# Attention and a depthwise convolution: crossed taps in freed score banks, six taps on TensorE for two pairs, all orders rewritten

**Profile.** How to read it: one execution, slowest core, us unless ns; L and a number is a source line. 1 busy time by engine, 2 the same in 40 slices (tenths; PEclk the granted TensorE clock), 3 DMA queues, 4 the chain that set the end, 5 groups by cost and what they waited for, 6 DMA issues and landing times.

```text
span 33.9 us, 624 instructions
## 1 busy us (share of the span) xinstructions
PE 23.9 (70%) x207; PEld 14.6 (43%) x207; DVE 21.5 (63%) x51; ACT 18.0 (53%) x56; POOL 14.1 (42%) x32
## 2 busy tenths in 40 slices
PE   0599999532599999958899999979488962900000
PEld 0233152330599978434666448645426502400000
DVE  0300000698966107999846999999999799997000
ACT  0098004997979940999599998652600035080000
POOL 3994490000037550099190599492558000073000
PEclk9999999999955559999999999999999999999995
DMA  0079500000000000000000000000003130000440
GB/s 0 0 171 352 203 0 0 0 0 0 0 0 0 0 0 0 0 0 0 0 19 0 0 0 0 0 0 0 0 0 134 38 138 0 0 0 0 163 153 2
DMA packets 1090, 1.16 MB, mean 34 GB/s; under 512 B 256, under 2 KB 832, under 8 KB 1088
## 3 DMA queue, kind: packets, MB, share of 16 engines
q1 hardware_dynamic: 864, 1.05, 9.1%
q10 hardware_dynamic: 224, 0.09, 1.1%
HBM read 0.62 MB, written 0.52 MB: 34 GB/s over the span
## 4 chain that ended last, share of the span: by engine, by line
DVE 40%; PE 38%; POOL 5%; issue 5%; ACT 2%
DVE acc L309 18%; PE bank L417 10%; PE bank L478 9%; PE bank L455 6%; DVE neg_max L280 6%; POOL weights L177 5%; PE bank L395 5%; PE bank L428 5%; DVE y L296 4%; DVE flipped L289 3%; DVE acc L316 3%; PE bank L441 2%; ACT masked L209 2%; DVE split L275 1%; DVE result L322 1%
## 5 line engine op out<-in xcount | busy, mean ns | idle before, releaser
L177 POOL TENSOR_SCALAR weights<-expd,inv_sum 128x256 f32<-128x256 f32 x16 | 8.2, 527 | 9.8 <-DVE inv_sum L285 9.8
L229 ACT ACTIVATE expd<-bank,neg_max 128x256 f32<-128x256 f32 x16 | 7.5, 484 | 1.7 <-DVE neg_max L280 1.7
L280 DVE TENSOR_REDUCE neg_max<-bank 128x2 f32<-128x512 f32 x8 | 5.3, 681 | 2.4 <-PE bank L428 2.2
L309 DVE SCALAR_TENSOR_TENSOR acc<-y,pa,acc 128x256 f32<-128x256 f32 x12 | 5.9, 523 | 0.0
L275 DVE SCALAR_TENSOR_TENSOR split<-bank,pa,masked 128x256 fp32r<-128x256 f32 x4 | 1.9, 481 | 5.1 <-ACT masked L209 5.0
L441 PE MATMUL bank<-ident,weights 128*128 128x128 f32 x32 | 4.7, 282 | 0.5 <-POOL weights L177 0.2
L470 PE MATMUL bank<-y,tap_diag 64*64 64x256 f32 x32 | 4.4, 387 | 1.0 <-ACT uncrossed L240 1.0
L183 POOL TENSOR_TENSOR result<-uncrossed,acc 128x256 f32<-128x256 f32 x3 | 2.5, 840 | 5.2 <-DVE acc L316 5.2
L455 PE MATMUL bank<-flipped,values 128*64 128x256 f32 x32 | 4.1, 387 | 0.7 <-DVE acc L316 0.7
L471 PE MATMUL bank<-y,tap_diag 64*64 64x256 f32 x32 | 4.3, 388 | 0.0
L441 PEld LDWEIGHTS bank<-ident,weights 128*128 128x128 f32 x32 | 3.4, 141 | 2.1 <-POOL weights L177 2.0
(11 more groups left out here) (31 smaller groups left out, 24.9 us busy)
## 6 DMA issues: line engine op xcount, KB each, us to landing
xc<-x SPq DMA_DIRECT2D x2, 256.0 KB, 2.9
out<-result SPq DMA_DIRECT2D x4, 128.0 KB, 1.9
pb<-pack_b ACTq DMA_DIRECT2D x1, 48.2 KB, 3.3
pa<-pack_a ACTq DMA_DIRECT2D x1, 40.5 KB, 2.9
```

Source lines behind the costliest of these rows:

```text
L177: nc.gpsimd.tensor_scalar(weights[:, i, h, :], expd[:, i, h, :], inv_sum[:, i, h:h + 1], 1.0, ALU.mult, ALU.mult).then_inc(weights_set, 1)
L229: last = nc.scalar.activation(expd[:, i, h, :], score_bank[i % 3][:, N * h:N * h + N], ACT.Exp, bias=neg_max[:, i, h:h + 1], accum_out=row ...
L280: nc.vector.tensor_reduce(neg_max[:, i, :], score_bank[i % 3][:].rearrange("p (h m) -> p h m", h=HALF), AX_X, ALU.max, negate=True).then_i ...
L309: nc.vector.scalar_tensor_tensor(acc[:, j], tap_view(j, t), pa[:, TAP + t:TAP + t + 1], acc[:, j] if n else tap_view(j, CENTRE), ALU.mult, ...
```

**Starting point.**

| | us |
|---|---|
| time, median of 3 (lowest, highest) | 35.48 (35.41, 35.62) |
| profiled execution, its own time | 35.7 |
| its span, first to last instruction | 33.9 |
| TensorE matmul busy | 23.9 (70%) |
| VectorE busy | 21.5 (63%) |
| ScalarE busy | 18.0 (53%) |
| GpSimd busy | 14.1 (42%) |
| granted clock of TensorE, mean | 0.937 of full |
| chain that ended last, share of VectorE / TensorE / GpSimd | 40% / 38% / 5% |

**Task.**

```python
# x: (8, 16, 16, 64); b images, n = 256 places, 64 channels
f = xf @ Wf + bf                  # 64 -> 8
g = xf @ Wg + bg                  # 64 -> 8
hh = xf @ Wh + bh                 # 64 -> 64
attn = softmax(einsum('bnd,bmd->bnm', g, f), axis=-1)
o = einsum('bnm,bmc->bnc', attn, hh) @ Wo + bo
y = gamma * o + xf
# depthwise 3x3, SAME, centre tap replaced by 1
out = conv_depthwise(y, kernel with centre 0) + y
```

**Patch.** The crossed sums of the pairs get a bank each from those that are free by then (7, 2, 0, 7), and the last mixing goes to a former score bank. The last two pairs have six taps on TensorE (three straight, three crossed) and two on VectorE. The last pair's crossed sum is no longer copied out: VectorE adds it straight from its bank, in two halves of 64 partitions, each stored by its own transfer. The warm-up matmuls read a constant of ones. The weight product, its copy and the value bias come earlier in the lists of TensorE, ScalarE and VectorE, the last values product later, and the other orders are rewritten too. ScalarE copies flips 3, 5, 6 and 7, VectorE flips 0, 1, 2 and 4.

```diff
@@ -52,8 +52,11 @@
 TAPS = [(dy, dx) for dy in range(3) for dx in range(3)]
 CENTRE = TAPS.index((1, 1))
 OUTER = [t for t in range(len(TAPS)) if t != CENTRE]
-STRAIGHT_TAPS, CROSSED_TAPS, DVE_TAPS = OUTER[0:2], OUTER[2:4], OUTER[4:]
-PE_TAPS = STRAIGHT_TAPS + CROSSED_TAPS
+PE_DIAGS = 6
+STRAIGHT = [(0, 1), (0, 1), (0, 1, 4), (0, 1, 4)]
+CROSSED = [(2, 3), (2, 3), (2, 3, 5), (2, 3, 5)]
+DVE_TAPS = [[t for n, t in enumerate(OUTER) if n not in STRAIGHT[j] + CROSSED[j]] for j in range(PAIRS)]
+FLIPPED_BY_ACT = (3, 5, 6, 7)
 
 
 WF, WG = 0, STACK
@@ -82,8 +85,8 @@
 
         score_bank = bank[0:3]
         flip_bank = bank[3:5]
-        mix_bank = bank[5:7]
-        crossed_bank = bank[7]
+        mix_bank = [bank[5], bank[6], bank[5], bank[1]]
+        crossed_bank = [bank[7], bank[2], bank[0], bank[7]]
         fg_bank = [bank[4:6], bank[6:8]]
         weight_bank = bank[3]
         value_bank = bank[3:7]
@@ -91,11 +94,10 @@
         pa = sb("pa", [P, PACK_A])
         pb = sb("pb", [C, PACK_B])
         xc = sb("xc", [P, PAIRS, N])
-        junk = sb("junk", [P, 512], BF16)
         ones = sb("ones", [P, P])
         ident = sb("ident", [P, P])
         eye = sb("eye", [P, C])
-        tap_diag = sb("tap_diag", [P, len(PE_TAPS), C])
+        tap_diag = sb("tap_diag", [P, PE_DIAGS, C])
         wv = sb("wv", [P, PAIR, C])
         bias_y = sb("bias_y", [P, 1])
         masked = sb("masked", [P, QUADS, 2, N], F32R)
@@ -115,30 +117,37 @@
 
         pa_in, pb_in = sem("pa_in"), sem("pb_in")
         x_in = [sem(f"x_in{q}") for q in range(QUADS)]
-        junk_set, ident_set, ones_set, tap_set, pads_set, wv_zero, eye_set = (
-            sem(n) for n in ("junk_set", "ident_set", "ones_set", "tap_set", "pads_set", "wv_zero", "eye_set"))
+        ident_set, ones_set, tap_set, pads_set, wv_zero, eye_set = (
+            sem(n) for n in ("ident_set", "ones_set", "tap_set", "pads_set", "wv_zero", "eye_set"))
         wv_psum, wv_set, bias_set = sem("wv_psum"), sem("wv_set"), sem("bias_set")
         fg_psum, masked_set, split_set = sem("fg_psum"), sem("masked_set"), sem("split_set")
         value_psum, value_set = sem("value_psum"), sem("value_set")
         score_psum, max_set, exp_set = sem("score_psum"), sem("max_set"), sem("exp_set")
         inv_set, weights_set, flip_psum = sem("inv_set"), sem("weights_set"), sem("flip_psum")
-        even_flipped, odd_flipped = sem("even_flipped"), sem("odd_flipped")
+        act_flipped, dve_flipped = sem("act_flipped"), sem("dve_flipped")
         mix_psum, y_set, conv_psum, conv_step = sem("mix_psum"), sem("y_set"), sem("conv_psum"), sem("conv_step")
         part_set, uncrossed_set = sem("part_set"), sem("uncrossed_set")
         result_set, last_set, stored = sem("result_set"), sem("last_set"), sem("stored")
+        unit = nc.const_aps.tensor(1.0, [P, 512], BF16)
 
         def tap_view(j, t):
             dy, dx = TAPS[t]
             return y[:, j, dy:dy + ROWS, dx:dx + COLS]
 
         def mixed(j):
-            return mix_bank[j % 2][:, 0:N]
+            return mix_bank[j][:, 0:N]
 
         def straight(j):
-            return mix_bank[j % 2][:, N:2 * N]
+            return mix_bank[j][:, N:2 * N]
 
         def crossed(j):
-            return crossed_bank[:, N * (j % 2):N * (j % 2) + N]
+            return crossed_bank[j][:, 0:N]
+
+        def flipped_by(i):
+
+            if i in FLIPPED_BY_ACT:
+                return act_flipped, FLIPPED_BY_ACT.index(i) + 1
+            return dve_flipped, sum(k not in FLIPPED_BY_ACT for k in range(i + 1))
 
         block = ctx.enter_context(nc.Block())
 
@@ -151,8 +160,8 @@
                 sp.wait_ge(result_set, j + 1)
                 sp.dma_start(out[:, j, :], result[:, j, :]).then_inc(stored, 16)
             sp.wait_ge(last_set, 1)
-            sp.dma_start(out[:, PAIRS - 1, :], result[:, PAIRS - 1, :]).then_inc(stored, 16)
-            sp.wait_ge(stored, 16 * PAIRS)
+            sp.dma_start(out[0:C, PAIRS - 1, :], result[0:C, PAIRS - 1, :]).then_inc(stored, 16)
+            sp.wait_ge(stored, 16 * (PAIRS + 1))
 
         @block.gpsimd
         def _(pool):
@@ -167,7 +176,7 @@
             nc.gpsimd.tensor_tensor(eye[:], ident[:, 0:C], ident[:, C:P], ALU.add).then_inc(eye_set, 1)
             pool.wait_ge(eye_set, 1)
             pool.wait_ge(pa_in, 16)
-            for n, t in enumerate(PE_TAPS):
+            for n, t in enumerate(OUTER[:PE_DIAGS]):
                 nc.gpsimd.tensor_scalar(tap_diag[:, n, :], eye[:], pa[:, TAP + t:TAP + t + 1], 1.0,
                                         ALU.mult, ALU.mult).then_inc(tap_set, 1)
 
@@ -200,8 +209,7 @@
             act.dma_start(pa[:], pack_a).then_inc(pa_in, 16)
             act.dma_start(pb[:], pack_b).then_inc(pb_in, 16)
 
-            act.wait_ge(junk_set, 1)
-            nc.scalar.activation(warm[:], junk[:, 0:1], ACT.Exp)
+            nc.scalar.activation(warm[:], unit[:, 0:1], ACT.Exp)
 
             def mask_high(q, w):
 
@@ -230,9 +238,9 @@
                                                 bias=neg_max[:, i, h:h + 1], accum_out=row_sum[:, i, h:h + 1])
                     last.then_inc(exp_set, 1)
 
-            def keep_odd_flip(i):
+            def keep_flip(i):
                 act.wait_ge(flip_psum, i + 1)
-                nc.scalar.copy(flipped[:, i].rearrange("p h n -> p (h n)"), flip_bank[i % 2][:]).then_inc(odd_flipped, 1)
+                nc.scalar.copy(flipped[:, i].rearrange("p h n -> p (h n)"), flip_bank[i % 2][:]).then_inc(act_flipped, 1)
 
             def uncross(j):
                 act.wait_ge(conv_psum, j + 1)
@@ -243,29 +251,30 @@
 
             mask_high(0, 0)
             mask_high(0, 1)
+            keep_weights()
             mask_high(1, 0)
-            keep_weights()
             mask_high(1, 1)
             exponentiate(0)
+            exponentiate(1)
             keep_values(0)
-            exponentiate(1)
             keep_values(1)
             exponentiate(2)
             exponentiate(3)
+            exponentiate(4)
             keep_values(2)
-            keep_odd_flip(1)
-            exponentiate(4)
             keep_values(3)
-            keep_odd_flip(3)
             exponentiate(5)
+            keep_flip(3)
             exponentiate(6)
             exponentiate(7)
+            keep_flip(5)
             uncross(0)
-            keep_odd_flip(5)
             uncross(1)
-            keep_odd_flip(7)
+            keep_flip(6)
+            keep_flip(7)
             uncross(2)
-            uncross(3)
+            act.wait_ge(last_set, 2)
+            act.dma_start(out[C:P, PAIRS - 1, :], result[C:P, PAIRS - 1, :]).then_inc(stored, 16)
 
         @block.vector
         def _(dve):
@@ -284,9 +293,9 @@
                 dve.wait_ge(exp_set, 2 * (i + 1))
                 nc.vector.reciprocal(inv_sum[:, i, :], row_sum[:, i, :]).then_inc(inv_set, 1)
 
-            def keep_even_flip(i):
+            def keep_flip(i):
                 dve.wait_ge(flip_psum, i + 1)
-                nc.vector.tensor_copy(flipped[:, i].rearrange("p h n -> p (h n)"), flip_bank[i % 2][:]).then_inc(even_flipped, 1)
+                nc.vector.tensor_copy(flipped[:, i].rearrange("p h n -> p (h n)"), flip_bank[i % 2][:]).then_inc(dve_flipped, 1)
 
             def residual(j):
                 dve.wait_ge(mix_psum, j + 1)
@@ -305,22 +314,23 @@
                     dve.wait_ge(y_set, j + 1)
                 else:
                     dve.wait_ge(conv_step, done[j, n - 1])
-                t = DVE_TAPS[n]
+                t = DVE_TAPS[j][n]
                 nc.vector.scalar_tensor_tensor(acc[:, j], tap_view(j, t), pa[:, TAP + t:TAP + t + 1],
                                                acc[:, j] if n else tap_view(j, CENTRE), ALU.mult, ALU.add).then_inc(conv_step, 1)
                 done[j, n] = len(done) + 1
 
             def add_straight(j):
-                dve.wait_ge(conv_step, done[j, len(DVE_TAPS) - 1])
+                dve.wait_ge(conv_step, done[j, len(DVE_TAPS[j]) - 1])
                 dve.wait_ge(conv_psum, j + 1)
                 nc.vector.tensor_tensor(acc[:, j].rearrange("p r c -> p (r c)"), straight(j),
                                         acc[:, j].rearrange("p r c -> p (r c)"), ALU.add).then_inc(part_set, 1)
 
-            def add_last_crossed():
-                dve.wait_ge(part_set, PAIRS)
-                dve.wait_ge(uncrossed_set, 2 * PAIRS)
-                nc.vector.tensor_tensor(result[:, PAIRS - 1, :], uncrossed[:, PAIRS - 1, :],
-                                        acc[:, PAIRS - 1].rearrange("p r c -> p (r c)"), ALU.add).then_inc(last_set, 1)
+            def add_last_crossed(b):
+                if b == 0:
+                    dve.wait_ge(part_set, PAIRS)
+                rows, other = slice(C * b, C * b + C), slice(C * (1 - b), C * (1 - b) + C)
+                nc.vector.tensor_tensor(result[rows, PAIRS - 1, :], crossed(PAIRS - 1)[other],
```

(93 more changed lines are left out.)

**Outcome.** The edit saved 11.3% of the run time.

| | before | after |
|---|---|---|
| time, median (lowest, highest) | 35.55 us (35.41, 35.67) | 31.59 us (31.37, 32.18) |
| ratio to before | | 0.8868, 95% interval 0.88 to 0.8937 |
| profiled execution, its own time | 35.7 us | 31.37 us |
| its span | 33.9 us | 29.5 us |
| TensorE / VectorE / ScalarE / GpSimd busy | 23.9 / 21.5 / 18.0 / 14.1 us | 23.4 / 20.0 / 17.0 / 14.4 us |

The kernel is 3.96 us faster, where 2.7 us was forecast. A kernel this short varies from one execution to the next: beside the experiments, in two groups, the kernel before ran between 33.2 and 36.42 us, with medians of 35.14 and 34.36 us.

What follows compares the result with a forecast made beforehand. The prediction took two stretches, head and tail, to lie on the chain that ends last: 35.48 - 1.9 (head) + 0.2 (dependent taps) - 1.0 (tail) = 32.8 us, 8 in 10 between 32.1 and 33.9 us.

Steps and rivals of the forecast that it cites:

- the head: Up to the score of image 3: earlier weight copy and bias, fewer products ahead of that score; gain 1.9 us.
- the tail: Third residual to last sum: VectorE drops four taps, TensorE gets six for four; 5.8 to 4.7 us, gain 1.0 us.
- The failed step: Head: values products start at about 7.9 us, twelve at 0.216 us take 2.6 us, score starts at about 10.4 us.
- The term put at nothing: Start of the kernel up to the first score: no gain forecast.
- the second quad's split: Head, VectorE: behind two row maxima, ends at about 10.1 us, binds the score only if the clock stays high.
- The middle: Score of image 3 to third residual: VectorE nearly full, head's gain kept except 0.2 us for pair 1's dependent taps.
- The store: End of the kernel: last store split, same latency behind it, no gain.
- The forecast's way to the other side: Reciprocals and flip copies wait, last normalisations no earlier, longer convolutions alone end the kernel: 35.8 us; chance of slower 0.05.

**Why the prediction was wrong.**

The direction was right, and so were the two places where time was to be gained, the head (up to the score of image 3) and the tail (from the third residual on). The time missed the range (31.59 us against 32.1 to 33.9 us) because the head was priced too low: 1.9 us was forecast, and the score of image 3 came 12.23 - 9.13 = 3.10 us earlier.

- **The failed step: twelve values products at 0.216 us each, as what the score of image 3 waits for.** The forecast had them start at 7.9 us, take 2.6 us, and let that score start at about 10.4 us. It carried the price of the products before, 3.45 us for sixteen at the lower clock level (1.2 GHz), over to the kernel after. But the same step moved them directly behind the first scores. Before, TensorE had been idle for 0.85 us ahead of the scores and 1.05 us ahead of the products, and the granted clock fell to 0.50 from about 9.3 us on. After, it stays at 1.00, and twelve products take 1.60 us. They are then no longer what the score waits for: TensorE is idle for 0.38 us behind them, until ScalarE's exponential of image 0 has freed the score bank. With the orders of the head alone, the products did start at 7.90 us, and the score at 9.89 us: this step was worth 0.5 us of the miss.
- **The term put at nothing: the start up to the first score.** No gain was forecast there. The first score starts at 6.70 us in place of 7.29 us, since the projections ran at 376 ns a matmul in place of 631 ns, and this puts the score of image 3 at 9.13 us, 0.76 us ahead of the 9.89 us that the head's orders gave alone. So of the 1.3 us by which that score came before its forecast, 0.76 us is this and 0.5 us the failed step. With the changed kernel's warm-up put back to the old one, the first score came at 7.47 us and the median was 32.14 us, just inside the forecast range.
- **Main cause of the outcome: the orders of the head.** With them alone, and the old warm-up, banks, taps and tail, the kernel took 33.39 us (33.24 to 33.67) against 35.14 us (34.12 to 36.42) beside it, 1.75 us less by the medians and 0.73 us less than the fastest execution beside it. In the profiled executions the interval from the first score to that of image 3 fell from 4.94 to 2.43 us, exactly to that of the changed kernel, and the span from 33.9 to 31.9 us.
- **What of it is the clock.** Filling TensorE's two idle stretches with matmuls that nobody reads, and no other change, kept the granted clock at 1.00 in the profiled execution: the sixteen products took 2.02 us, and the interval was 3.51 us. So 1.43 us of the 2.51 us is the clock. The other 1.08 us is the earlier bias, with which the products start 0.44 us behind the first score in place of 1.57 us; moving the fourth product behind the score gave nothing more, since that time became the wait for the exponential. This division rests on one profiled execution of each; the medians of the filled kernel and of the one beside it (34.23 and 34.36 us) do not tell them apart. And the idle time does not make the clock fall each time: two executions of the unchanged kernel, at 33.2 and 33.46 us, had a mean granted clock of 1.00. The Trainium skill, page "TensorE: Matmul & The Clock Gate", section "What's actually happening", says that the throttled state is the default and activity releases it; the trace agrees, as the granted clock was back from 0.50 to 1.00 by 13 us, after TensorE had worked without a pause from 8.86 us on.
- **A wait that the forecast had wrong: the second quad's split.** The forecast had VectorE end this split of f and g of images 4 to 7 at about 10.1 us and hold the score of image 3 back if the clock stayed high. It ended at 9.31 us, after that score had started at 9.13 us, and in the code image 3, of the first quad, does not need it. The exponential took that place, 0.38 us behind the products both in the changed kernel and with the head's orders alone.
- **The earlier first score is not safely the new warm-up's.** Profiled with the new warm-up it came at 6.70 us in the changed kernel, at 7.10 us with the last mixing in its old bank, at 7.46 us with four taps for all pairs (where most projections took 631 ns), and at 7.32 us in the old kernel, which gained nothing by it (35.75 us against 35.14 us). With the old warm-up it came between 7.29 and 7.54 us, but the fastest execution of the changed kernel with the old warm-up, 31.37 us, equals the fastest of the changed kernel. What sets the rate of the projections stays open. The Trainium skill, page "TensorE: Matmul & The Clock Gate", section "What's actually happening", says too that the number of slow matmuls at the start differs between runs of one kernel; the 631 and 376 ns behind one warm-up, in two kernels that are alike up to there, agree.
- **The middle kept the gain.** A loss of 0.2 us was forecast, and 0.05 us was measured, from that score to the third residual. With the head's orders alone, on the old banks, 0.37 us was lost there.
- **The tail: right in size, incomplete in cause.** 1.0 us was forecast (5.8 to 4.7 us) and 1.00 us measured (5.82 to 4.82 us). It was put down to four taps less on VectorE. Yet in the changed kernel with only the last mixing put back in its old bank the tail took 5.55 us, and with only the four taps given back to VectorE 5.86 us. Against 5.82 us before, where the last sum is one operation and not two, each alone gives 0.27 us or nothing. Only together do they give 1.00 us: without the freed bank TensorE waits 1.06 us for VectorE ahead of the last mixing, and without the taps moved VectorE has no pause. That the forecast had the size right without the bank is in part luck.
- **The store.** No gain was forecast. From the end of the last sum to the end of the span it takes 2.39 us with the store in two halves on two queues, and 2.74 us before. The four changed kernels profiled lie at 2.35 to 2.4 us, the four with one store at 2.70 to 3.17 us. The split was not tried by itself.

The forecast's way to the other side, that the longer convolutions end the kernel while nothing else comes earlier, did not happen: VectorE waits 0.48 us for the last of them, and every event ahead of them is earlier.

**What to carry to other kernels.**

When a change closes an idle gap of TensorE, do not price the matmuls behind it at the duration they had before: look at the granted clock of that stretch, and sum once at each level. Then look up in the code which counts the next step waits for: once a term shrinks, another wait ends last. Where two changes stand on one wait loop between two engines, price them together, since either alone may give nothing. In a kernel of some 30 us, compare intervals between named events in the traces before trusting a difference of medians under 1 us.

**What the runs showed of the hardware.**

- In the profiled executions the granted clock fell to 0.50 behind idle stretches of 0.85 and 1.05 us with 0.51 us of scores between them, when TensorE had just started on the products, and it was back at 1.00 by 13 us, behind products and scores without a pause. In the one profiled execution with these stretches filled by matmuls that nobody reads it stayed at 1.00, and also where the idle stretches were 0.38 and 0.44 us (the head's orders alone). At the end it stayed at 1.00 through the last 3.9 us without a matmul in the changed kernel with the old warm-up, while in the changed kernel, whose last matmul ends at 25.7 us, it read 0.58 between 28 and 29 us and 0.50 behind that. So the length of an idle stretch alone does not say whether the level falls.
- The granted clock of the profile does not show the level at the start. It reads 1.00 from 4.4 to 5.0 us both where the projections take 631 ns and where they take 376 ns. The Trainium skill, page "TensorE: Matmul & The Clock Gate", section "Seeing it yourself", warns that the recorded clock events have been unreliable on trn2; the trace agrees, and the matmuls' durations are the check.
- The mean granted clock of an execution ranks its time only in part. In one group of seven executions of the kernel before, those at 1.00 took 33.2 and 33.46 us, those at 0.976 and 0.977 took 34.36 and 34.2 us, and those at 0.931 to 0.947 took 35.02 to 35.8 us. In the other group one at 0.997 took 36.42 us, and two at 0.907 took 35.14 and 35.2 us. The mean also counts the end of the span, where no matmul runs.
